# Attention scores over full 128-row tiles, with queries spread to a block-diagonal operand

**Profile.** The page is one execution under the profiler, slowest core; times in us unless marked ns, Lnnn a source line. Parts: engine busy times, 40 slices in busy tenths (PEclk is TensorE's granted clock), DMA queues, the critical chain, the costliest instruction groups (busy, mean ns, idle before and its releaser), DMA issues. The chain is left out here.

```text
span 2315.7 us, 48058 instructions
## 1 busy us (share of the span) xinstructions
PE 2025.7 (87%) x18173; PEld 1542.2 (67%) x18173; DVE 1765.1 (76%) x4753; ACT 1227.2 (53%) x2340; POOL 262.2 (11%) x552
## 2 busy tenths in 40 slices
PE   3999999999968999999989977799999986599507
PEld 3787887878758987777766756577777765244207
DVE  2888888888758868888876777666666568787886
ACT  2555555555542217777766645454444445318747
POOL 0111111111101101111101133000000022100000
PEclk9999999999988999999999989899999998799859
DMA  6121211212105541111100011211211110002442
GB/s 180 49 50 48 50 50 48 50 49 50 49 20 225 216 154 26 27 26 27 26 17 1 1 42 33 111 74 74 111 74 74 74 46 29 0 1 109 179 147 73
DMA packets 123592, 155.71 MB, mean 67 GB/s; under 512 B 47562, under 2 KB 104291, under 8 KB 119267
## 3 DMA queue, kind: packets, MB, share of 16 engines
q1 hardware_dynamic: 117368, 149.92, 20.1%
q10 hardware_dynamic: 5994, 2.70, 0.4%
HBM read 110.11 MB, written 25.69 MB: 59 GB/s over the span
## 5 line engine op out<-in xcount | busy, mean ns | idle before, releaser
L1702 DVE TENSOR_TENSOR arena<-arena 128x512 f32<-128x512 f32 (+1 forms) x256 | 170.6, 685 | 67.2 <-ACT arena L1740 62.0
L1740 ACT ACTIVATE arena<-banks,b1c 128x512 f32<-128x512 f32 x192 | 131.7, 687 | 168.3 <-PE banks L1615 168.2
L1625 PEld LDWEIGHTS banks<-w2a,arena 128*128 128x128 f32 x1024 | 124.1, 192 | 28.7 <-issue 28.7
L885 PE MATMUL banks<-we,arena 128*128 128x128 f32 x1024 | 135.3, 287 | 3.9 <-DVE arena L949 0.5
L885 PEld LDWEIGHTS banks<-we,arena 128*128 128x128 f32 x1024 | 125.4, 199 | 11.8 <-DVE arena L949 11.0
L498 PE MATMUL banks<-arena,wk 128*128 128x128 f32 x1024 | 126.7, 278 | 1.1 <-DVE arena L606 1.1
L539 PE MATMUL banks<-wv,arena 128*128 128x512 f32 x256 | 125.0, 611 | 2.6 <-ACT arena L652 2.6
L1190 ACT ACTIVATE arena<-arena 128x512 f32<-128x512 f32 x128 | 80.8, 631 | 86.5 <-DVE arena L1142 86.5
L1625 PE MATMUL banks<-w2a,arena 128*128 128x128 f32 x1024 | 124.7, 275 | 0.0
L1068 PE MATMUL banks<-arena 128*128 128x512 f32 x256 | 122.2, 600 | 0.2 <-ACT arena L1196 0.2
L498 PEld LDWEIGHTS banks<-arena,wk 128*128 128x128 f32 x1024 | 121.0, 194 | 1.7 <-DVE arena L606 1.5
(11 more groups left out here) (271 smaller groups left out, 5197.9 us busy)
## 6 DMA issues: line engine op xcount, KB each, us to landing
arena<-coef_scratch SPq DMA_DIRECT2D x32, 2048.0 KB, 7.1
arena<-arena SPq DMA_DIRECT2D x256, 64.0 KB, 2.0
gated_scratch<-arena SPq DMA_DIRECT2D x16, 768.0 KB, 3.2
arena<-gated_scratch SPq DMA_DIRECT2D x16, 768.0 KB, 4.3
arena<-z1T_scratch SPq DMA_DIRECT2D x128, 64.0 KB, 2.2
arena<-ctxT_scratch SPq DMA_DIRECT2D x32, 256.0 KB, 2.8
arena<-in_ctx SPq DMA_DIRECT2D x64, 64.0 KB, 2.0
z1T_scratch<-arena SPq DMA_DIRECT2D x64, 64.0 KB, 1.7
```

Source lines behind the costliest of these rows:

```text
L885: mm = pe.matmul(ps[:, OUT + g.par, j * D:(j + 1) * D], xs[g.par][:, n, j * P:(j + 1) * P], k.we0[:, n, :], start=n == 0, stop=n == EXPERT ...
L1625: mm = pe.matmul(ps[:, OUT + g.par, j * D:(j + 1) * D], hT[g.par][:, c, j * P:(j + 1) * P], w, start=c == 0, stop=c == CHUNKS2 - 1)
L1702: dve.tensor_tensor(hT[g.par][rows, c, :], hT[g.par][rows, c, :], wide_coef[g.par][rows, e, :], ALU.mult).then_inc(s["scaled"].sem, 1)
L1740: act.activation(hT[g.par][:, c, :], ps[:, HID + c % NHID, :], ACT.Gelu, bias=k.b1c[:, c:c + 1])\
```

**Starting point.**

| what | value |
|---|---|
| median of 3 runs | 2316.26 us (2314.57 to 2317.52) |
| the profiled execution's own time | 2317.52 us |
| span of its profile | 2315.7 us |
| PE (TensorE) busy | 2025.7 us, 87% |
| PEld (weight loads, beside the matmuls) busy | 1542.2 us, 67% |
| DVE (VectorE) busy | 1765.1 us, 76% |
| ACT (ScalarE) busy | 1227.2 us, 53% |
| POOL (GpSimd) busy | 262.2 us, 11% |
| first attention | from about 47 to about 670 us |

**Task.**

```python
def _L0_xattn_ref(x, latents, ...):          # x = context, latents = layernormed x
    h, d = (8, 64)                           # INNER = 512
    xn = layer_norm(x, gamma_x, beta_x)
    ln = layer_norm(latents, gamma_l, beta_l)
    q = (ln @ Wq).reshape(b, m, h, d)
    kv_x, kv_l = xn @ Wkv, ln @ Wkv
    k_x = rope_rotate_k(k_x)                 # k*cos + [-k[32:], k[:32]]*sin, per head
    k = concatenate([k_x, k_l]); v = concatenate([v_x, v_l])    # 64 + 64 keys
    sim = einsum('bhid,bhjd->bhij', q * d ** -0.5, k)
    return einsum('bhij,bhjd->bhid', softmax(sim), v).reshape(b, m, 512) @ Wo

x = x + tanh(g_xattn[0]) * _L0_xattn_ref(ctx, _layernorm(x), ...)
```

**Modification.** The scores were made by 16 matmuls per tile, each on a 64x64 quarter of the array (one head of one sequence). Now they are made by 8 matmuls on the full array: a group of two heads of one sequence, all 128 rows of the contraction, with the queries in a block-diagonal operand in which each head's columns are zero on the other head's rows. VectorE makes this operand from the queries in PSUM by a multiplication with a 0/1 mask, which replaces ScalarE's copy of the queries. The columns of Wq and Wk are permuted once at the start (four VectorE copies), so that in each group the first halves of both heads lie on partitions 0 to 63 and the second halves on 64 to 127. The rotation's swap then takes two DMAs of 64 rows where it took four of 32. Score banks, softmax, transposes and the product with the values go by sequence and no longer by head parity. ScalarE's order of work is changed too.

```diff
@@ prepare @@
+        for dst, src in ((k.wq0, wq_raw), (k.wk0, wk_raw)):
+            to = dst[:, :].rearrange("p (c s h i) -> p s c h i", s=2, h=2, i=HD0 // 2)
+            of = src.rearrange("p (c h s i) -> p s c h i", s=2, h=2, i=HD0 // 2)
+            for half in range(2):
+                dve.tensor_copy(to[:, half], of[:, half]).then_inc(built, 1)
         dve.tensor_scalar(bv_wide, k.konst[:, C_ONES:C_ONES + P], bcol[:, 0:1], None, ALU.mult).then_inc(built, 1)
@@ attention0, sync @@
-                for r in range(0, P, 32):
-                    sp.dma_start(kr[r:r + 32, :], kc[r ^ 32:(r ^ 32) + 32, :]).then_inc(swapped.at(t), 16)
+                for to, of in ((slice(0, 64), slice(64, P)), (slice(64, P), slice(0, 64))):
+                    sp.dma_start(kr[to, :], kc[of, :]).then_inc(swapped.at(t), 16)
@@ attention0, tensor @@
                 pe.wait_ge(*s["klat"](t))
-                pe.wait_ge(*s["q_sb"](t))
-                for c in range(HPAIRS):
-                    for o, b in ((0, 0), (1, 1), (0, 1), (1, 0)):
-                        dims = slice(64 * o, 64 * o + 64)
-                        mm = pe.matmul(ps[64 * b:64 * b + 64, 6 + o, c * P:(c + 1) * P], QT[dims, c, b, :],
-                                       KT[dims, c, :, b, :], start=True, stop=True)
-                mm.then_inc(s["s_psum"].sem, 1)
+                pe.wait_ge(*s["qbd"](t))
+                for b in range(PAIR):
+                    for c in range(HPAIRS):
+                        mm = pe.matmul(ps[:, 6 + b, c * P:(c + 1) * P], QBD[:, c, b].rearrange("p h i -> p (h i)"),
+                                       KT[:, c, :, b, :], start=True, stop=True)
+                    mm.then_inc(s["s_psum"].sem, 1)
...
                         mm = pe.matmul(ps[b * 64:b * 64 + 64, 2 + h // 4, (h % 4) * VW:(h % 4 + 1) * VW],
-                                       probT[:, h % 2, h // 2, b * 64:b * 64 + 64], V[t.par][:, b, h, :],
+                                       probT[:, b, h // 2, (h % 2) * 64:(h % 2) * 64 + 64], V[t.par][:, b, h, :],
@@ attention0, vector @@
-                dve.wait_ge(*s["s_psum"](t))
-                for o in range(2):
+                for b in range(PAIR):
...
+                    dve.wait_ge(*s["s_psum"](t, b + 1))
...
             if t := at(1):
+                wide = [P, HPAIRS * PAIR, 2, SEQ]
+                dve.wait_ge(*s["q_psum"](t))
+                dve.tensor_tensor(QBD.rearrange("p c b h i -> p (c b) h i"),
+                                  ps[:, 3, :].rearrange("p (n i) -> p n i", i=SEQ).unsqueeze(2).broadcast_to(wide),
+                                  k.konst[:, C_HEAD:C_HEAD + 2].unsqueeze(1).unsqueeze(3).broadcast_to(wide), ALU.mult)\
+                    .then_inc(s["qbd"].sem, 1)
+
                 dve.wait_ge(*swapped(t))
@@ attention0, scalar @@
+            weights(0)
             if t := at(-1):
                 act.wait_ge(*s["ot_psum"](t))
                 act.activation(oT, ps[:, 5, :], ACT.Copy).then_inc(s["ot_sb"].sem, 1)
...
                 act.activation(kc, ps[:, 0, :], ACT.Copy).then_inc(s["kc"].sem, 1)
-            weights(0)
+            weights(1)
             if t := at(1):
                 act.wait_ge(*s["k_psum"](t))
                 act.activation(KT[:, :, 1], ps[:, 1, :].rearrange("p (c b i) -> p c b i", c=HPAIRS, b=PAIR),
                                ACT.Copy).then_inc(s["klat"].sem, 1)
-            weights(1)
-            if t := at(1):
-                act.wait_ge(*s["q_psum"](t))
-                act.activation(QT.rearrange("p c b i -> p (c b i)"), ps[:, 3, :], ACT.Copy).then_inc(s["q_sb"].sem, 1)
```

More of the change, by code:

```diff
@@ L47 @@
 QMAX_A, QMAX_W, QSIG = 32767.0, 7.0, 65536.0
-C_IDENT, C_COS, C_SIN, C_IOTA, C_MASK8, C_CAUSAL, C_MHALF, C_ONES = \
-    0, 128, 192, 256, 264, 272, 336, 340
+C_IDENT, C_COS, C_SIN, C_IOTA, C_MASK8, C_CAUSAL, C_MHALF, C_HEAD, C_ONES = \
+    0, 128, 192, 256, 264, 272, 336, 340, 342
 C_END = C_ONES + 128
@@ L221, in prepare @@
     k.gates, k.spike_gate = sb("gates", [P, 8]), sb("spike_gate", [P, 1])
-    gates_raw = raw(8)
+    gates_raw, wq_raw, wk_raw = raw(8), raw(INNER), raw(INNER)
     k.wq0, k.wk0, k.wv0 = (sb(n, [P, INNER]) for n in ("wq0", "wk0", "wv0"))
@@ L263, in prepare @@
         (gates_raw[:, 4:8], a["g_ffn"].partition_broadcast(P)),
-        (k.wq0[:, :], a["L0_xattn_Wq"]), (k.wk0[:, :], wkv[:, 0:INNER]), (k.wv0[:, :], wkv[:, INNER:2 * INNER]),
+        (wq_raw, a["L0_xattn_Wq"]), (wk_raw, wkv[:, 0:INNER]), (k.wv0[:, :], wkv[:, INNER:2 * INNER]),
         (k.wo0[:, :, :], a["L0_xattn_Wo"].rearrange("(c p) d -> p c d", p=P)),
@@ L379, in tensor @@
         pe.wait_ge(turned_sb, 6)
-        pe.wait_ge(built, 1)
+        pe.wait_ge(built, 5)
         pe.matmul(ps[:, 7, 0:D], w2_raw[:, D:2 * D], woT, start=True, stop=True)
@@ L390, in ready @@
         eng.wait_ge(gates_ready, 2)
-        eng.wait_ge(built, 1)
+        eng.wait_ge(built, 5)
         eng.wait_ge(turned_sb, 9)
@@ L412, in attention0 @@
     rotA, rotB = k.take(512), k.take(512)
-    QT = k.take(HPAIRS * P).rearrange("p (c b i) -> p c b i", c=HPAIRS, b=PAIR)
+    QBD = k.take(HPAIRS * PAIR * P).rearrange("p (c b h i) -> p c b h i", c=HPAIRS, b=PAIR, h=2)
     V = [v.rearrange("p (b h e) -> p b h e", b=PAIR, e=VW) for v in two(PAIR * H0 * VW)]
-    mx = k.take(2 * HPAIRS)
-    prob = k.take(2 * 512).rearrange("p (o n) -> p o n", o=2)
-    probT = k.take(2 * 512).rearrange("p (o c n) -> p o c n", o=2, c=HPAIRS)
+    mx = k.take(PAIR * HPAIRS)
+    prob = k.take(PAIR * 512).rearrange("p (b n) -> p b n", b=PAIR)
+    probT = k.take(PAIR * 512).rearrange("p (b c n) -> p b c n", b=PAIR, c=HPAIRS)
     rec = k.take(H0)
@@ L422, in attention0 @@
         zhat=1, z_ready=3, ctxT_sb=1, k_psum=2, kc=1, q_psum=1, v_psum=2, kcos=1, ksin=1,
-        krot=1, klat=1, q_sb=1, v_sb=2, s_psum=1, smax=2, sshift=2, prob=2, pt_psum=2, pt_sb=2, av=1, recip=1,
+        krot=1, klat=1, qbd=1, v_sb=2, s_psum=2, smax=2, sshift=2, prob=2, pt_psum=2, pt_sb=2, av=1, recip=1,
         onorm=1, ot_psum=1, ot_sb=1, out_psum=1))
-    ctx_loaded, swapped = k.transfers(T, "ctx_loaded"), k.transfers(T, "keys_swapped", 4)
+    ctx_loaded, swapped = k.transfers(T, "ctx_loaded"), k.transfers(T, "keys_swapped", 2)
     preset = k.sem("L0_preset")
@@ L526, in body @@
                     pe.wait_ge(*s["klat"](at(1)))
-                for o in range(2):
-                    pe.wait_ge(*s["prob"](t, o + 1))
+                for b in range(PAIR):
+                    pe.wait_ge(*s["prob"](t, b + 1))
                     for c in range(HPAIRS):
-                        mm = pe.transpose(ps[:, o, c * P:(c + 1) * P], prob[:, o, c * P:(c + 1) * P], k.ident)
+                        mm = pe.transpose(ps[:, b, c * P:(c + 1) * P], prob[:, b, c * P:(c + 1) * P], k.ident)
                     mm.then_inc(s["pt_psum"].sem, 1)
@@ L545, in body @@
                 if at(1):
-                    pe.wait_ge(*s["q_sb"](at(1)))
+                    pe.wait_ge(*s["qbd"](at(1)))
                 for h in range(H0):
@@ L577, in body @@
             if t := at(0):
-                dve.wait_ge(*s["s_psum"](t))
-                for o in range(2):
-                    sc = ps[:, 6 + o, :].rearrange("p (c n) -> p c n", c=HPAIRS)
-                    m = mx[:, o * HPAIRS:(o + 1) * HPAIRS]
+                for b in range(PAIR):
+                    sc = ps[:, 6 + b, :].rearrange("p (c n) -> p c n", c=HPAIRS)
+                    m = mx[:, b * HPAIRS:(b + 1) * HPAIRS]
+                    dve.wait_ge(*s["s_psum"](t, b + 1))
                     dve.tensor_reduce(m, sc, AX.X, ALU.max).then_inc(s["smax"].sem, 1)
-                    dve.wait_ge(*s["smax"](t, o + 1))
-                    dve.tensor_tensor(prob[:, o].rearrange("p (c n) -> p c n", c=HPAIRS), sc,
+                    dve.wait_ge(*s["smax"](t, b + 1))
+                    dve.tensor_tensor(prob[:, b].rearrange("p (c n) -> p c n", c=HPAIRS), sc,
                                       m.unsqueeze(2).broadcast_to([P, HPAIRS, P]), ALU.subtract)\
@@ L625, in body, with weights @@
         def body(at):
-            def weights(o):
+            def weights(b):
                 if t := at(0):
-                    act.wait_ge(*s["sshift"](t, o + 1))
-                    act.activation(prob[:, o], prob[:, o], ACT.Exp, scale=HD0 ** -0.5).then_inc(s["prob"].sem, 1)
+                    act.wait_ge(*s["sshift"](t, b + 1))
+                    act.activation(prob[:, b], prob[:, b], ACT.Exp, scale=HD0 ** -0.5).then_inc(s["prob"].sem, 1)
+            weights(0)
             if t := at(-1):
@@ L653, in body @@
             if t := at(0):
-                for o in range(2):
-                    act.wait_ge(*s["pt_psum"](t, o + 1))
-                    act.activation(probT[:, o].rearrange("p c n -> p (c n)"), ps[:, o, :], ACT.Copy)\
+                for b in range(PAIR):
+                    act.wait_ge(*s["pt_psum"](t, b + 1))
```

(4 more changed lines are left out.)

**Forecast.** TensorE was taken to set the first attention's pace; with several chains near 10.2 us, the step was to go from 9.64 to about 10.35 us. 0.71 us times 64 tiles is 45 us; 2316 + 45 gives 2361 us, 80% range 2343 to 2382.

**Outcome.** Run time went up by 1.1%.

| | before | after |
|---|---|---|
| median | 2316.89 us (4 runs, 2314.57 to 2319.26) | 2342.06 us (4 runs, 2339.95 to 2344.86) |
| span of the profile | 2315.7 us | 2335.8 us |
| usual step of the first attention | 9.65 us | 10.10 us |
| start of the first and of the last tile's scores (63 steps) | 52.6 and 663.4 us | 53.0 and 688.7 us |
| start of the last update of `x` in the first attention | 674.1 us | 701.3 us |

The ratio of the times is 1.0109, with a 95% interval of 1.0092 to 1.0127: the change makes the kernel slower by 1.1%. The range forecast, 2343 to 2382 us, missed the median by 1 us, and the forecast growth of 45 us is 1.8 times the measured 25 us.

A forecast was written before the change was run, and what follows sets the result against it.

The forecast's parts named there:

- TensorE sets the pace of the first attention: First attention: TensorE, busy 98.47 of 100 us against VectorE's 82.02, was taken to set the step of 9.64 us.
- the scores cost 1.0 us more: TensorE's score matmuls, first attention: 32 quarter records at 0.86 us become 16 full records at 1.86 us, 1.0 us more.
- two waits of 0.24 us absorb up to 0.48 us: TensorE's waits at L490 (VectorE's product) and L514 (its normalised tile) were to absorb up to 0.48 us per step.
- The step of 10.16 us: First attention: what TensorE alone was said to ask per step, after dearer scores and absorbing waits, about 10.16 us.
- with several chains near 10.2 us: First attention: several chains near 10.2 us were expected to give a period of about 10.35 us, 0.71 us more.
- VectorE's chain was held to have little slack left: VectorE, first attention: about 9.2 us busy, with little slack in its chain from one normalised tile to the next.
- VectorE's masked product takes 1.2 us and mostly fills the wait for the swapped keys: VectorE's added product of 1,024 columns: estimated 1.2 us, just ahead of a swapped-keys wait of 0.9 us per tile that shrinks.
- ScalarE's new order makes the key copies later: ScalarE, first attention: its new order was to make the key copies later, near to when TensorE needs them; no size given.
- the copies at the start add 2 us: Kernel start: four copies ahead of VectorE's work that all wait for were to add about 2 us.
- The rival that the step would stay at 9.6 us: Swapped-keys wait (0.9 us) set the period, TensorE's records overlap better: about 2316 us; chances given: same 0.03, faster 0.06.

**Why the prediction had the cause right and the size wrong.**

**The main cause.** The change is slower because TensorE makes the scores more slowly. On quarters of the array 32 records passed in 0.86 us, and a gap of 0.17 us stood behind them, also where TensorE waited for no other engine; the full form takes 1.78 us for 16 records and has no gap, 0.75 us more per tile. With half of the full-form matmuls left out, and all else of the change kept, the kernel took 2311.01 us against 2312.29 us for the kernel before: the loss was gone. The Trainium skill, TensorEngine Tiling, section Key Properties, says that different tiles of the array can load weights and multiply in parallel, which the 0.86 us for 32 records agrees with. A zero block in the operand costs as much as data: half of the full form's products are with zeros, and its 16 records take as long as the 16 of the keys (1.79 us from start to start), whose operands have no zero blocks.

**Where the rest of the price went.** The usual step grew by 0.45 us (9.65 to 10.10), not by 0.75. The runs fit two limits, of which the larger sets the step. One is a loop over two engines: VectorE's maximum over the scores, its softmax part and the normalised tile; TensorE from the transpose of that tile to the next scores; and the maximum again. The step less the delay from TensorE's first score load to that maximum gives the rest of the loop:

| kernel | delay to the maximum | usual step | step - delay |
|---|---|---|---|
| before | 1.17 | 9.65 | 8.48 |
| before, product added on VectorE | 1.17 | 9.65 | 8.48 |
| changed, half of the scores | 0.97 | 9.44 | 8.47 |
| changed, one signal for all scores | 2.09 | 10.57 | 8.48 |
| before, four full-array matmuls added on TensorE | 1.17 | 10.24 | 9.07 |
| changed | 1.20 | 10.10 | 8.90 |

In the first four the rest is 8.48 us: the loop binds, and TensorE waits. In the last two the step is longer than the loop asks for, and TensorE runs with hardly a gap: its own program is the limit. Before, TensorE stood idle twice per step for 0.24 us, ahead of the transposes of the output and ahead of that of the normalised tile. Of the first, 0.17 us is the gap that follows the quarter form in any case, so the waits came to 0.07 and 0.24 us and TensorE's program needed 9.65 - 0.31 = 9.34 us. With 0.75 us more it needs 10.09, and 10.10 was measured. So about 0.3 us of the price fell into the two waits. Adding 0.89 us of TensorE work to the kernel before, and nothing else, made the step 0.59 us longer: again 0.30 us was absorbed.

**Step by step.**

- That TensorE sets the pace of the first attention: only after the change. Before, the loop above did, and TensorE's 98.47 of 100 us busy did not show it, since it stood idle for 0.24 us only, twice per step.
- That the scores cost 1.0 us more: 0.75 us measured. The sum took the quarter form at 0.86 us without the gap behind it, and the full form at the duration of the keys' row, 1.86 us, where the next load starts after 1.79. That two waits of 0.24 us absorb up to 0.48 us: they absorbed about 0.3, as 0.17 us of one was that same gap. The step of 10.16 us that came of the two terms for TensorE alone is near the measured 10.10, in good part by luck, since the gap was left out of one term and counted in the other.
- The failed step: 0.19 us were added on top, "with several chains near 10.2 us", for a period of 10.35 us. VectorE's chain was held to have little slack left. It had 0.42 us: the loop asked for 8.48 + 1.20 = 9.68 us, and the step was 10.10 us, TensorE's program alone. Over 64 tiles the addition makes 12 us of the miss of 19 us (2361 us forecast, 2342 measured), and the 0.06 us by which 10.16 was too high makes 4 us.
- That VectorE's masked product takes 1.2 us and mostly fills the wait for the swapped keys: right, 1.215 us. Its effect on the step is none. With it added to the kernel before, the time was 2315.15 against 2312.29 us (interval of the ratio 0.9988 to 1.0013) and the usual step stayed at 9.65 us; with it moved to ScalarE in the changed kernel, the step stayed at 10.10 us and the time was 2342.99 us.
- That ScalarE's new order makes the key copies later: right. They start 3.66 and 4.66 us after the first score load, where they started 2.69 and 3.71 us after it, but the later one ends 0.86 us before TensorE takes up the transposes that wait for it.
- That the copies at the start add 2 us: the four took 0.8 us of VectorE, and the first scores start 0.4 us later, which is less than that start differs from one profile to another (51.6 to 53.0 us). The sum, 2316 + 45, left the 2 us out.
- What the forecast left out: the kernel before lost 3.8 us to 11 disturbed steps. In six of them the swapped keys were late, and in four TensorE waited for VectorE right behind such a step. The profile after had no late swap and no disturbed step, and so gave the 3.8 us back. How steady this is stays open: the version with the product on ScalarE, with two DMAs too, had swaps that landed after up to 4.2 us and four steps of 10.41 to 10.45 us.
- The rival that the step would stay at 9.6 us because the wait for the swapped keys set it: wrong. Filling that wait almost wholly, in the kernel before, left the step at 9.65 us.

**What protects the result.** The signal per sequence is part of the new form and worth much: with one signal for both, the delay to the maximum grew from 1.20 to 2.09 us, the loop bound again, and the kernel took 2376.44 us, against 2342.06 with two. Without the permutation of the weights it took 2345.23 us at the same step.

**What to carry to other kernels.**

Give each limit a sum of its own, the busy program of one engine and each loop that runs through several, and take the largest; do not add a margin because several are near, since in this regular pipeline the step was the larger limit to within 0.02 us. Small waits on a nearly full engine are the mark of such a loop: they say how much work the engine can take for nothing, here about 0.3 us of 0.75. First take out of them the gaps that the engine has without a wait, for which a step that waits for nobody is the place to look. Matmuls that fit quarters of the array should stay there unless something on the path is worth more than the added time (here 1.78 us against 1.03), and where a long group of matmuls feeds another engine, a signal per half keeps that engine's chain off the path.

**What the runs showed of the hardware.**

- Score records on quarters of the array, 64x64 by 128 columns in float32, passed at 0.86 us for 32, 27 ns each; on the full array, 128x128 by 128 columns, at 1.78 us for 16, 111 ns each. A full-array load behind the quarter form started 0.17 us after its end, in the first step of the kernel before and in every step of the version with matmuls added. Behind the values' matmuls, on 128x64 tiles, the gap was 0.07 us, to quarters as to the full array. With its gap the quarter form was 1.7 times as fast for the same scores.
- VectorE's product from PSUM with both inputs broadcast took 1.215 us for 1,024 columns, against 0.69 us for the products of 512. An estimate from these two is 1.03 ns per column and 0.17 us fixed.
- Two DMA issues of 64 rows took 1.11 us where four of 32 rows took 2.42; each landed after 2.3 us (128 KB by the page's count) instead of 2.0 us (64 KB). These are medians: the latest of the kernel before landed after 3.5 us, and with two DMAs the latest landed after 2.5 us in the changed kernel and after 4.2 us with the product on ScalarE.
